# Weighed values and context turned by VectorE in blocks of 32 rows, with every second head in a group

## The chip, the cores and the metric

The kernel runs on one core of a Trainium2 chip. The metric is the device time of one execution in microseconds (us), the median of several runs. TensorE multiplies matrices, VectorE and ScalarE do elementwise work and read the results in PSUM, GpSimd does elementwise work on SBUF and issues DMAs, SyncE issues DMAs.

## What is computed

A transformer block on 4 sequences of 512 tokens of 256 columns, all in float32: layer normalisation, attention with 16 heads of 16 columns, and a mixture of 8 experts with one expert per token; both are added to the input.

```
xn = layernorm(x)
qkv = xn @ Wqkv_w.T + Wqkv_b                       # 16 heads of 16
scores = einsum('bthd,bshd->bhts', q, k) / 4
ctx = einsum('bhts,bshd->bthd', softmax(scores), v)
attention = ctx @ out_w.T + out_b
top1 = argmax(xn @ gate_weight.T)                  # capacity 320 tokens per expert
experts = combine(gelu(dispatch(xn) @ wi) @ wo)
out = x + attention + experts
```

## The kernel before

The program is written engine by engine: each engine has one queue in a fixed order, and semaphores tie the queues together. The first half (to some 210 us of the profile) normalises, projects, routes and runs the experts; it is the same before and after, but for the order in which heads are laid into `stack`. The second half is attention, and the change lies there.

Attention goes over 16 groups (g = 0 to 15) of 4 heads: 4 groups a sequence, 2 groups a pair (p = g // 2, u = g % 2). For a group there are two kinds of product, both of `stack`, each two matmuls of 512 columns into two PSUM banks:
- `scores(g, k)`, k = 0 to 7 (S0 to S7 in the text), whose exponential ScalarE writes into `probs` (L772);
- `max_scores(g + 2, c)`, c = 0 to 7 (M0 to M7), the scores of the group two ahead in the other orientation, of which VectorE takes row maxima (`reduce_max`, L959). GpSimd splits these maxima (`split_max`, its cast is L521), TensorE turns them (`turn_max`), ScalarE copies them, and a DMA lays them into `stack` as rows that the scores subtract.

The sixteen products of a group go in the order S0 M0 S1 M1 S2 M2 S3 M3 M4 S4 S5 M5 S6 M6 S7 M7 into three slots of two banks, in turn. `free_slot` holds TensorE back until the product three places earlier has been read:

```
SCORES_AT = (0, 2, 4, 6, 9, 10, 12, 14)
MAXIMA_AT = (1, 3, 5, 7, 8, 11, 13, 15)
```

Groups 14 and 15 have no maxima left to do. `weigh(g, st)` multiplies the exponentials of one quarter st of the keys with the values (`vslot`, which holds a column of ones for the row sums) into bank 6, four heads in four strips of 32 rows; the fourth quarter of a group is weighed inside the next group, in two halves, after S1 and after S2.

Before the change the weighed values leave bank 6 so: ScalarE copies them (`take_out`, `poT`), TensorE turns them by identity into bank 7 (`turn_out`), VectorE takes the reciprocal of the sums and multiplies (`normalise`, between M4 and M5), and once a pair is complete TensorE turns `ctx_sb` into bank 7 (`turn_context`), ScalarE copies it as the high part (`take_context`), VectorE subtracts for the low part (`context_low`), and TensorE projects (`project`, two halves in two groups), ScalarE copies and GpSimd adds (`accumulate`).

Of the kernel before, what the change touches and what calls it, by code (L numbers as in the profile page):

```python
# [17 lines left out]
F32 = mybir.dt.float32  # L18
# [23 lines left out]
def transformer_block(nc, x_in, wqkv_in, bqkv_in, wo_in, bo_in, gate_in, wi_in, wout_in, out):  # L42
# [43 lines left out]
    with ctx:  # L86
# [60 lines left out]
        poT, at = place("poT", [P, 2, S], F32, r_weights)  # L147
        ctx_sb, at = place("ctx_sb", [P, TB, P], F32, at)
# [5 lines left out]
        mpart, at = place("mpart", [P, 2, 2, HG * TB], F32R, at)  # L154
        rsum, at = place("rsum", [P, 2, TB, HG], F32, at)
# [97 lines left out]
        s_st, s_exp, s_pv, s_po = sem("s_st"), sem("s_exp"), sem("s_pv"), sem("s_po")  # L253
        s_pt, s_rs, s_ctx = sem("s_pt"), sem("s_rs"), sem("s_ctx")
        s_cT, s_cTh, s_cTl, s_prj = sem("s_cT"), sem("s_cTh"), sem("s_cTl"), sem("s_prj")
        s_last_po, s_last_pt, s_last_rs = sem("s_last_po"), sem("s_last_pt"), sem("s_last_rs")
# [20 lines left out]
        LAST_OUT, LAST_CONTEXT, LAST_PROJECTED = (7, 0), (1, 2), (3, 4)  # L277
# [31 lines left out]

        def head_pair(g, pr, half, is_k, rows):  # L310

            lo = half * HALF_ROWS
            return stack[lo:lo + rows, g // GPB % 2, int(is_k), g % GPB * HP + pr, :]
# [31 lines left out]
        def _(sp):  # L345
# [51 lines left out]
            def load_max(g):  # L397

                sp.wait_ge(s_mev, g + 1)
                for r in range(2):  # L400
                    for half in range(2):
                        row = half * HALF_ROWS + MAX_ROW + r
                        dst = stack[row:row + 1, g // GPB % 2, 0, g % GPB * HP:(g % GPB + 1) * HP, :].rearrange(
                            "r m (i t) -> r (m i) t", t=P)
                        src = mrow[16 * r + 8 * half:16 * r + 8 * half + 8, g % 2, :]
                        sp.dma_start(dst.bitcast(F32), src.bitcast(F32)).then_inc(d_mrow[g % 2], 16)
# [16 lines left out]
        def _(pool):  # L423
# [58 lines left out]
            def load_stack(p, sides=(0, 1)):  # L482

                b = p // 2
                for which in sides:
                    for r, part in enumerate((Q_TERMS, K_TERMS)[which]):
                        src = parts_d[b, which, part][p % 2 * P:(p % 2 + 1) * P, :].rearrange(
                            "(m h c) s -> h c m s", h=2, c=HD)
# [26 lines left out]
            def split_max(g):  # L515
# [5 lines left out]
                pool.tensor_copy(mpart[:, u, 0, :], negm[:, u, :]).then_inc(s_mhi, 1)  # L521
                pool.wait_ge(s_mhi, g + 1)
                pool.tensor_tensor(mpart[:, u, 1, :], negm[:, u, :], mpart[:, u, 0, :].bitcast(F32), ALU.subtract
                                   ).then_inc(s_msplit, 1)

            def copy_v(g):

                u = g % 2
                if g > 1:
                    pool.wait_ge(s_pv, TB * g - TB)  # L530
                b, c = divmod(g, GPB)
                src = vg[:, b * TB:(b + 1) * TB, c * HG * HD:(c + 1) * HG * HD]
                pool.tensor_copy(vslot[:, u, :, :, 0:HD], src.rearrange("p t (j c) -> p t j c", j=HG)
                                 ).then_inc(s_vslot, 1)
# [7 lines left out]
            for e in range(1, E - 1):  # L542
# [6 lines left out]
                if e == 2:  # L549
                    pool.memset(vslot[:, :, :, :, HD:HD + 1], 1.0).then_inc(s_vz, 1)  # L550
                if e == 5:
                    pool.wait_ge(s_vz, 2)
                    copy_v(0)
                    split_max(0)
# [63 lines left out]
        def _(act):  # L618
# [129 lines left out]
            def take_out(g):  # L748

                act.wait_ge(s_pv, TB * g + TB)  # L750
                if g > 1:
                    act.wait_ge(s_pt, g - 1)
                act.activation(poT[:, g % 2, :], ps[:, 6, :], ACT.Copy).then_inc(s_po, 1)  # L753

            def take_context(q):
                act.wait_ge(s_cT, q + 1)
                act.activation(ctxT_h[:], ps[:, 7, :], ACT.Copy).then_inc(s_cTh, 1)
# [19 lines left out]
            for g in range(GROUPS):  # L777
# [3 lines left out]
                if g > 0:  # L781
                    take_out(g - 1)
# [13 lines left out]
            act.wait_ge(s_pv, TB * GROUPS)  # L796
            for half, col in enumerate(halves):
                act.activation(poT[:, 1, col], ps[:, 6, col], ACT.Copy).then_inc(s_last_po, 1)
            for half, col in enumerate(halves):
                act.wait_ge(s_last_cT, half + 1)  # L800
                act.activation(ctxT_h[:, col], ps[:, LAST_CONTEXT[half], col], ACT.Copy).then_inc(s_last_high, 1)

        @block.vector
        def _(dve):
# [196 lines left out]
            def normalise(g):  # L1001
# [456 lines left out]
```

## Time and profile before

| what | value |
|---|---|
| median of 3 runs | 408.96 us (407.28 to 409.97) |
| the profiled execution | 410.47 us, span 408.0 us |
| busy in the span: TensorE, VectorE | 375.5 us (92%), 274.9 us (67%) |
| busy in the span: ScalarE, GpSimd | 257.8 us (63%), 190.6 us (47%) |

The span is what the profiler saw between the first and the last instruction; the execution's time is a little longer. Busy shares are averages over stages with different limits. In rows of the profile PE is TensorE, DVE VectorE, ACT ScalarE, POOL GpSimd; L959 is line 959 of the kernel; a row with xN stands for N instructions in a row.

### The profile page before, as it was taken

Reading aid. Unit: us, or ns where it says so; the run is one execution under the profiler, and the core shown is the slowest. Engines: PE = TensorE matmul, PEld = TensorE weight load, DVE = VectorE, ACT = ScalarE, POOL = GpSimd, SP = SyncE. Lnnn points to the kernel's source line nnn. Section 1 sums busy time; section 2 is a strip of 40 time slices with the busy share of each in tenths; the row PEclk is TensorE's granted clock in tenths of the full one; section 3 lists DMA queues with packets and bytes.
Section 4 is the critical chain, followed back from the end, with each engine's and each line's share of the span. In section 5 each row is a group of like instructions: output and inputs, shape, how many; then the busy total and the mean of one; then the engine's idle time right before and its main releaser. Section 6 shows DMA issues by size and latency. Waiting matters only on the chain.

```text
span 408.0 us, 6755 instructions
## 1 busy us (share of the span) xinstructions
PE 375.5 (92%) x2569; PEld 249.6 (61%) x2569; DVE 274.9 (67%) x364; ACT 257.8 (63%) x348; POOL 190.6 (47%) x264
## 2 busy tenths in 40 slices
PE   7698995999999999999989999999999999999982
PEld 6577784999989889899953334334444443443331
DVE  4885672437567575756667888888888988886103
ACT  1366451756738474564746778778877877797770
POOL 2304557066622527222262457756666568554120
PEclk9899997899999999999998999999999999999998
DMA  6782777996954766621143160622507161100101
GB/s 221 224 342 91 257 273 263 339 317 188 256 190 137 212 181 199 208 70 70 35 112 83 55 157 2 147 64 79 134 4 155 53 152 60 40 15 2 55 1 51
DMA packets 35947, 56.02 MB, mean 137 GB/s; under 512 B 4350, under 2 KB 22796, under 8 KB 35916
## 3 DMA queue, kind: packets, MB, share of 16 engines
q1 hardware_dynamic: 27344, 34.22, 25.4%
q0 software_dynamic: 7344, 20.20, 18.9%
q10 hardware_dynamic: 1228, 1.19, 0.9%
q8 instruction: 20, 0.33, 0.4%
q14 instruction: 11, 0.09, 0.1%
HBM read 37.37 MB, written 17.83 MB: 135 GB/s over the span
## 4 chain that ended last, share of the span: by engine, by line
PE 66%; DVE 15%; ACT 6%; DMA 4%; issue 4%; POOL 2%; SPq 0%; ACTq 0%; DVEq 0%
PE ps L1327 13%; PE ps L1067 11%; PE ps L1069 9%; PE ps L1068 9%; PE ps L1205 9%; PE ps L1062 7%; PE ps L1311 7%; DVE negm L959 6%; DVE wi_l L911 2%; POOL slots_scratch L464 2%; ACT probs L772 2%; DMA acc<-in_L_attn_hidden_states 1%; DMA stack<-mrow 1%; DVE hidden L985 1%; DMA slots_scratch<-xn,to_slot 1%
## 5 line engine op out<-in xcount | busy, mean ns | idle before, releaser
L959 DVE TENSOR_REDUCE negm<-ps 128x2 f32<-128x1024 f32 x128 | 153.4, 1223 | 37.0 <-PE ps L1205 36.3
L772 ACT ACTIVATE probs<-ps 128x1024 f32<-128x1024 f32 x128 | 126.9, 1023 | 42.1 <-PE ps L1311 40.6
L454 POOL TENSOR_TENSOR wo_l<-raw_wo,wo_h 128x1024 fp32r<-128x1024 f32 x16 | 39.3, 2458 | 77.4 <-ACT wo_h L654 77.3
L1327 PE MATMUL ps<-probs,vslot 128*32 128x512 f32 (+1 forms) x640 | 72.2, 524 | 2.6 <-ACT poT L753 2.5
L1205 PE MATMUL ps<-stack 48*128 48x512 f32 x256 | 60.3, 466 | 2.7 <-DVE negm L959 1.1
L985 DVE TENSOR_TENSOR hidden<-g,hidden 128x640 fp32r<-128x640 f32 x32 | 33.4, 1045 | 42.5 <-ACT hidden L723 42.5
L1311 PE MATMUL ps<-stack 50*128 50x512 f32 x256 | 54.4, 444 | 3.6 <-DVE negm L959 3.4
L492 POOL DMA_DIRECT2D stack<-parts_scratch x96 | 48.9, 522 | 1.5 <-PE ps L1069 1.3
L1205 PEld LDWEIGHTS ps<-stack 48*128 48x128 f32 x256 | 24.1, 185 | 36.2 <-DVE negm L959 14.1
L1067 PE MATMUL ps<-xdT_h,wi_h 128*128 128x320 f32 x128 | 42.0, 328 | 1.7 <-DVE xdT_l L916 1.7
L1311 PEld LDWEIGHTS ps<-stack 50*128 50x128 f32 x256 | 24.1, 187 | 30.4 <-issue 12.7
L1067 PE MATMUL ps<-hidden,wo_h 128*128 128x320 f32 x128 | 41.6, 325 | 0.0
L582 POOL TENSOR_TENSOR acc<-prj,acc 128x512 f32<-128x512 f32 x14 | 17.9, 1278 | 49.3 <-ACT prj L763 49.3
L1068 PE MATMUL ps<-xdT_h,wi_l 128*128 128x320 f32 x128 | 40.7, 318 | 0.0
L1069 PE MATMUL ps<-xdT_l,wi_h 128*128 128x320 f32 x128 | 40.7, 318 | 0.0
L1069 PE MATMUL ps<-hidden,wo_h 128*128 128x320 f32 x128 | 39.6, 309 | 0.0
L1068 PE MATMUL ps<-hidden,wo_l 128*128 128x320 f32 x128 | 39.5, 309 | 0.0
L717 ACT ACTIVATE g<-ps 128x640 f32<-128x640 f32 x32 | 22.6, 706 | 25.3 <-PE ps L1069 24.7
L1327 PEld LDWEIGHTS ps<-probs,vslot 128*32 128x32 f32 x640 | 12.9, 108 | 25.0 <-issue 19.7
L464 POOL DMA_INDIRECT slots_scratch<-xn,to_slot x16 | 16.7, 1045 | 23.2 <-DVE to_slot L907 18.9
L1067 PEld LDWEIGHTS ps<-xdT_h,wi_h 128*128 128x128 f32 x128 | 25.1, 196 | 3.1 <-issue 3.1
L1067 PEld LDWEIGHTS ps<-hidden,wo_h 128*128 128x128 f32 x128 | 24.0, 188 | 3.2 <-issue 2.7
(157 smaller groups left out, 628.9 us busy)
## 6 DMA issues: line engine op xcount, KB each, us to landing
stack<-parts_scratch POOLq DMA_DIRECT2D x96, 128.0 KB, 3.4
raw_wi<-in_L_ffn_wi SPq DMA_DIRECT2D x16, 512.0 KB, 4.8
raw_wo<-in_L_ffn_wo SPq DMA_DIRECT2D x16, 512.0 KB, 4.9
parts_scratch<-parts SPq DMA_DIRECT2D x16, 512.0 KB, 5.1
slots_scratch<-zeros POOLq DMA_DIRECT2D x1, 2560.0 KB, 15.4
acc<-in_L_attn_hidden_states SPq DMA_DIRECT2D x4, 512.0 KB, 5.1
expert_rows_scratch<-y_rows SPq DMA_DIRECT2D x8, 256.0 KB, 2.1
out<-acc SPq DMA_DIRECT2D x3, 512.0 KB, 2.9
```

The source lines that it names most:

```text
L454: pool.tensor_tensor(piece(k, wi_l, wo_l), piece(k, raw_wi, raw_wo), piece(k, wi_h, wo_h).bitcast(F32), ALU.subtract).then_inc(w_lo[k], 1)
L492: pool.dma_start(dst.bitcast(F32), src[half]).then_inc(d_stack[p % 4], 16)
L772: act.activation(probs[:, st, HP * pr:HP * pr + HP, :], ps[:, 2 * slot:2 * slot + 2, :], ACT.Exp, scale=SCALE).then_inc(s_exp, 1)
L959: dve.tensor_reduce(negm[:, g % 2, c:HG * TB:8], ps[:, slot:slot + 2, :], AX_X, ALU.max, negate=True).then_inc(s_red, 1)
L985: dve.tensor_tensor(hidden[:, tiles, LOW, :], g32[:, j % 2, :, :], hidden[:, tiles, HIGH, :].bitcast(F32), ALU.subtract).then_inc(s_gl, 1)
L1062: return pe.transpose(dst, src, identity)
L1067: pe.matmul(dst, wh, xh, start=first, stop=False)
L1068: pe.matmul(dst, wl, xh, start=False, stop=False)
L1069: return pe.matmul(dst, wh, xl, start=False, stop=last)
L1205: last = pe.matmul(ps[:, 2 * slot + half, :], head_pair(g, pr, half, False, MAX_ROW)[:, t * P:(t + 1) * P], head_pair(g, pr, half, True, M ...
L1311: last = pe.matmul(ps[:, 2 * (at % 3) + half, :], head_pair(g, pr, half, True, ROWS)[:, st * P:(st + 1) * P], head_pair(g, pr, half, False ...
L1327: last = pe.matmul(ps[32 * j:32 * j + 32, 6, col], vslot[:, u, st, j, :], probs[:, st, j, col], start=(st == 0), stop=(st == TB - 1 and ha ...
```

## The change

VectorE turns blocks of 32 x 32 itself. A group's bank 6 holds four heads in four strips of 32 rows, 512 tokens wide; a VectorE transpose of every 32 x 32 block puts tokens on rows, with the 32 columns of a strip beside each other. To have the context of eight heads in the strips again after the second transpose, group u = 0 of a pair keeps its values in the strip's first 16 columns, u = 1 in the last 16, and so a group takes every second head (`first_pair`, `copy_v`, the layouts of `stack` and of the maxima). VectorE then takes the reciprocal of the sums (one column of each strip) and multiplies, now from SBUF, and transposes `ctx_sb` back when a pair is complete. TensorE's `turn_out` and `turn_context` and ScalarE's `take_out` are gone. `take_context` reads SBUF. `context_low` moves to GpSimd, ahead of its other work in odd groups; for the last pair it stays on VectorE.

```
-        poT, at = place("poT", [P, 2, S], F32, r_weights)
-        ctx_sb, at = place("ctx_sb", [P, TB, P], F32, at)
+        turned, at = place("turned", [P, S // 32, 32], F32, r_weights)
+        ctx_sb, at = place("ctx_sb", [P, S // 32, 32], F32, at)
+        ctxT, at = place("ctxT", [P, S], F32, at)
...
+        def first_pair(g):
+
+            return g % GPB // 2 * HG + g % 2
...
+            def context_low(q):
+
+                pool.wait_ge(s_cTh, q + 1)
+                pool.tensor_tensor(ctxT_l[:], ctxT[:], ctxT_h[:].bitcast(F32), ALU.subtract).then_inc(s_cTl, 1)
...
+                if u == 1 and p >= 1:
+                    context_low(p - 1)
                 if g in GATHER_AT:
...
-                if g > 0:
-                    take_out(g - 1)
                 if g + 1 < GROUPS:
                     turn_max(g + 1)
...
-            def normalise(g):
+            def turn_out(g):
 
                 u = g % 2
+                dve.wait_ge(s_pv, TB * g + TB)
+                if g > 0:
+                    dve.wait_ge(s_ctx, g)
+                dve.transpose(turned[:].rearrange("p b c -> p (b c)"), ps[:, 6, :]).then_inc(s_pt, 1)
                 dve.wait_ge(s_pt, g + 1)
-                rows = ps[:, 7, :].rearrange("p (i j c) -> p i j c", i=TB, j=HG)
-                dve.reciprocal(rsum[:, u], rows[:, :, :, HD]).then_inc(s_rs, 1)
-                dve.wait_ge(s_rs, g + 1)
+                sums = turned[:, :, 0] if u else turned[:, :, HD]
+                dve.reciprocal(rsum[:, u], sums).then_inc(s_rs, 1)
...
+                cols = slice(u * HD, (u + 1) * HD)
+                dve.tensor_tensor(ctx_sb[:, :, cols], turned[:, :, cols], rsum[:, u].unsqueeze(2).to_broadcast([P, S // 32, HD]),
                                   ALU.mult).then_inc(s_ctx, 1)
...
+            def turn_context(q):
+
+                dve.wait_ge(s_ctx, 2 * q + 2)
+                if q > 0:
+                    dve.wait_ge(s_cTh, q)
+                    dve.wait_ge(s_cTl, q)
+                dve.transpose(ctxT[:], ctx_sb[:].rearrange("p b c -> p (b c)")).then_inc(s_cT, 1)
...
-                    if g % 2 and g > 1 and c == 0:
-                        context_low(g // 2 - 1)
                     if g == 0 and c == 0:
                         rows_back(E - 1)
-                    if g > 0 and c == 4:
-                        normalise(g - 1)
...
+                    if g > 0 and c == 1:
+                        turn_out(g - 1)
+                    if g > 1 and g % 2 == 0 and c == 6:
+                        turn_context(g // 2 - 1)
...
                     if g > 0:
-                        pe.wait_ge(s_po, g)
+                        pe.wait_ge(s_pt, g)
...
-                if g > 0:
-                    if g + 1 < GROUPS:
-                        pe.wait_ge(s_mev, g + 2)
-                    else:
-                        pe.wait_ge(s_cTl, p)
-                    turn_out(g - 1)
                 max_scores(g + 2, 4)
...
                 if u == 1 and p >= 1:
-                    pe.wait_ge(s_ctx, g)
+                    pe.wait_ge(s_cTl, p)
...
-                if u == 0 and p >= 1:
-                    if p >= 2:
-                        pe.wait_ge(s_prj, 2 * p - 2)
-                    turn_context(p - 1)
                 weigh(g, 2)
```

At the end of the program the last group's values go the same way in two halves: transpose, reciprocal, multiplication and transpose of the first half, then of the second, all on VectorE, then ScalarE's high parts and VectorE's low parts, then the projection.

VectorE's queue from the first maximum of one group to the first of the next (negm are the maxima, ctx_sb the scaled context, rsum the reciprocals), before, over an odd and an even group:

```order
L959 TENSOR_REDUCE negm<-ps 128x2 [waits s_msplit,s_smax]
L1017 TENSOR_TENSOR ctxT_l<-ps,ctxT_h 128x512 [waits s_cTh]
L959 TENSOR_REDUCE negm<-ps 128x2 [waits s_smax] x4
L1006 RECIPROCAL rsum<-ps 128x16 [waits s_pt]
L1011 TENSOR_TENSOR ctx_sb<-ps,rsum 128x4x64 [waits s_cT,s_rs]
L959 TENSOR_REDUCE negm<-ps 128x2 [waits s_smax] x3
L959 TENSOR_REDUCE negm<-ps 128x2 [waits s_msplit,s_smax]
L959 TENSOR_REDUCE negm<-ps 128x2 [waits s_smax] x4
L1006 RECIPROCAL rsum<-ps 128x16 [waits s_pt]
L1011 TENSOR_TENSOR ctx_sb<-ps,rsum 128x4x64 [waits s_rs]
L959 TENSOR_REDUCE negm<-ps 128x2 [waits s_smax] x3
```

The same engine and place in the changed kernel, over an even group and the first rows of the next:

```order
L963 TENSOR_REDUCE negm<-ps 128x2 [waits s_msplit,s_smax]
L963 TENSOR_REDUCE negm<-ps 128x2 [waits s_smax]
L1011 STREAM_TRANSPOSE turned<-ps 128x512 [waits s_ctx,s_pv]
L1014 RECIPROCAL rsum<-turned 128x16 [waits s_pt]
L1019 TENSOR_TENSOR ctx_sb<-turned,rsum 128x16x16 [waits s_rs]
L963 TENSOR_REDUCE negm<-ps 128x2 [waits s_smax] x5
L1028 STREAM_TRANSPOSE ctxT<-ctx_sb 128x512 [waits s_cTl,s_cTh,s_ctx]
L963 TENSOR_REDUCE negm<-ps 128x2 [waits s_smax]
L963 TENSOR_REDUCE negm<-ps 128x2 [waits s_msplit,s_smax]
L963 TENSOR_REDUCE negm<-ps 128x2 [waits s_smax]
```

Reciprocal and multiplication moved from behind the fifth reduction to behind the second, with a transpose ahead of them; a second transpose stands behind the seventh reduction; the subtraction for the low part is gone.

TensorE's queue from the second half of the fourth weighing (256 columns) on, before:

```order
L1327 MATMUL ps<-probs,vslot 32x256 x4
L1205 MATMUL ps<-stack 128x512 x2
L1311 MATMUL ps<-stack 128x512 x2
L1205 MATMUL ps<-stack 128x512 x2
L1327 MATMUL ps<-probs,vslot 32x512 x4
L1062 MATMUL ps<-ident,poT 128x128 x4
L1205 MATMUL ps<-stack 128x512 x2
L1311 MATMUL ps<-stack 128x512 x4
L1327 MATMUL ps<-probs,vslot 32x512 x4
L1205 MATMUL ps<-stack 128x512 x2
```

And in the changed kernel (L1221 are maxima, L1327 scores, L1345 weighings there):

```order
L1345 MATMUL ps<-probs,vslot 32x256 x4
L1221 MATMUL ps<-stack 128x512 x2
L1327 MATMUL ps<-stack 128x512 x2
L1221 MATMUL ps<-stack 128x512 x2
L1345 MATMUL ps<-probs,vslot 32x512 x4
L1221 MATMUL ps<-stack 128x512 x2
L1327 MATMUL ps<-stack 128x512 x4
L1345 MATMUL ps<-probs,vslot 32x512 x4
L1221 MATMUL ps<-stack 128x512 x2
```

The four turns of `poT` between the first weighing of the group and M4 are gone; the rest stands as it stood.

## Rows read from the trace of the kernel before

**Rows 1.** Busy time of each engine in one stretch, most of groups 1 to 13

```profile
core 0: us, PE busy (x) PEld busy (x) DVE busy (x) ACT busy (x) POOL busy (x), PEclk, DMA share, GB/s
225.20:374.60 149.40, 145.09 (x1072) 60.71 (x1070) 132.37 (x134) 116.06 (x145) 93.89 (x133) 1.00 0.32 75
```

**Rows 2.** TensorE in order of time in group 6: start, duration, what

```profile
280.28 0.51 PE L1311 MATMUL ps<-stack 50*128 50x512 f32 x2 [0.31 <-DVE negm L959]
280.72 0.64 PE L1327 MATMUL ps<-probs,vslot 128*32 128x256 f32 x8
281.29 0.50 PE L1205 MATMUL ps<-stack 48*128 48x512 f32 x2
...
282.17 0.64 PE L1327 MATMUL ps<-probs,vslot 128*32 128x256 f32 x8
...
284.78 0.66 PE L1062 MATMUL ps<-ident,poT 128*128 128x128 f32 x4
...
286.27 1.06 PE L1327 MATMUL ps<-probs,vslot 128*32 128x512 f32 x8
287.26 0.50 PE L1205 MATMUL ps<-stack 48*128 48x512 f32 x2
...
288.83 0.50 PE L1205 MATMUL ps<-stack 48*128 48x512 f32 x2
```

**Rows 3.** VectorE in the same group; in brackets its idle time and what ended it

```profile
277.87 3.49 DVE L959 TENSOR_REDUCE negm<-ps 128x2 f32<-128x1024 f32 x3 [0.35 <-PE ps L1205]
281.83 1.23 DVE L959 TENSOR_REDUCE negm<-ps 128x2 f32<-128x1024 f32 x1 [0.47 <-PE ps L1205]
283.28 2.36 DVE L959 TENSOR_REDUCE negm<-ps 128x2 f32<-128x1024 f32 x2 [0.22 <-PE ps L1205]
...
287.05 0.25 DVE L1006 RECIPROCAL rsum<-ps 128x16 f32<-128x16 f32 x1
287.34 0.42 DVE L1011 TENSOR_TENSOR ctx_sb<-ps,rsum 128x256 f32<-128x256 f32 x1
...
289.37 2.36 DVE L959 TENSOR_REDUCE negm<-ps 128x2 f32<-128x1024 f32 x2 [0.33 <-PE ps L1205]
```

**Rows 4.** GpSimd in order of time: the cast that marks a group's last reduction

```profile
221.75 0.20 POOL L521 CAST mpart<-negm 128x16 fp32r<-128x16 f32 x1 [6.38 <-DVE negm L959]
...
374.64 0.20 POOL L521 CAST mpart<-negm 128x16 fp32r<-128x16 f32 x1 [0.83 <-DVE negm L959]
```

**Rows 5.** Groups of VectorE's instructions by shape: busy us, mean ns

```profile
L976 DVE COPY y_rows<-ps 128x512 f32<-128x512 f32 x8 | 5.5, 683 | 0.0
L1017 DVE TENSOR_TENSOR ctxT_l<-ps,ctxT_h 128x512 fp32r<-128x512 f32 x7 | 4.8, 682 | 4.6 <-ACT ctxT_h L757 4.6
```

**Rows 6.** An expert's subtraction on VectorE (minimum/median/maximum ns), and GpSimd beside it

```profile
L985 DVE TENSOR_TENSOR hidden<-g,hidden x32: 811/826/2103, 73.0 to 200.9; 128x640 fp32r<-128x640 f32 x32
...
162.10 1.59 DVE L985 TENSOR_TENSOR hidden<-g,hidden 128x640 fp32r<-128x640 f32 x1 [0.67 <-ACT hidden L723]
...
160.61 2.41 POOL L454 TENSOR_TENSOR wo_l<-raw_wo,wo_h 128x1024 fp32r<-128x1024 f32 x1 [2.60 <-ACT wo_h L654]
```

**Rows 7.** GpSimd in order of time in group 7, where it combines

```profile
292.58 1.89 POOL L569 TENSOR_TENSOR xn<-xn,weight 128x1024 f32<-128x1024 f32 x1
294.56 2.38 POOL L572 TENSOR_TENSOR acc<-acc,xn 128x1024 f32<-128x1024 f32 x1
...
301.72 1.29 POOL L582 TENSOR_TENSOR acc<-prj,acc 128x512 f32<-128x512 f32 x1 [2.26 <-ACT prj L763]
```

**Rows 8.** ScalarE in groups 14 and 15, and from the last weighing to the projection

```profile
379.86 2.86 ACT L772 ACTIVATE probs<-ps 128x1024 f32<-128x1024 f32 x3 [1.30 <-PE ps L1311]
...
385.44 2.86 ACT L772 ACTIVATE probs<-ps 128x1024 f32<-128x1024 f32 x3 [0.83 <-PE ps L1311]
...
391.12 2.86 ACT L772 ACTIVATE probs<-ps 128x1024 f32<-128x1024 f32 x3 [1.41 <-PE ps L1311]
...
396.98 0.66 ACT L798 ACTIVATE poT<-ps 128x256 f32<-128x256 f32 x2 [0.43 <-PE ps L1327]
...
399.85 0.39 PE L1067 MATMUL ps<-woT_h,ctxT_h 128*128 128x256 f32 x1 [0.49 <-DVE ctxT_l L1041]
```

More of the change, by code:

```diff
@@ L274, in transformer_block @@
         N_QK = B * QK_TILES
[L277 removed]
+        LAST_PROJECTED = (3, 4)
         MAXED = GROUPS - 2
@@ L399, in load_max @@
                 sp.wait_ge(s_mev, g + 1)
-                for r in range(2):
+                for pr in range(HP):
                     for half in range(2):
[L402 to L406, printed above, removed]
+                        row = half * HALF_ROWS + MAX_ROW
+                        dst = stack[row:row + 2, g // GPB % 2, 0, first_pair(g) + 2 * pr, :].rearrange("r (i t) -> r i t", t=P)
+                        at = 2 * TB * (HP * half + pr)
+                        sp.dma_start(dst.bitcast(F32), mrow[at:at + 2 * TB, g % 2, :].bitcast(F32)).then_inc(d_mrow[g % 2], 16)
             load_max(0)
@@ L1031, in _ @@
+            halves = [(slice(0, S // 2), slice(0, S // 64)), (slice(S // 2, S), slice(S // 64, S // 32))]
+            dve.wait_ge(s_pv, TB * GROUPS)
+            dve.wait_ge(s_ctx, GROUPS - 1)
+            dve.wait_ge(s_cTh, PAIRS - 1)
+            dve.wait_ge(s_cTl, PAIRS - 1)
+            for half, (col, blocks) in enumerate(halves):
+                dve.transpose(turned[:, blocks].rearrange("p b c -> p (b c)"), ps[:, 6, col]).then_inc(s_last_pt, 1)
                 dve.wait_ge(s_last_pt, half + 1)
-                rows = ps[:, LAST_OUT[half], half * S // 2:(half + 1) * S // 2].rearrange("p (i j c) -> p i j c", i=2, j=HG)
@@ L1038, in _ @@
-            for half in range(2):
-                col = slice(half * S // 2, (half + 1) * S // 2)
+                dve.tensor_tensor(ctx_sb[:, blocks, HD:], turned[:, blocks, HD:],
+                                  rsum[:, 1, blocks].unsqueeze(2).to_broadcast([P, S // 64, HD]), ALU.mult).then_inc(s_last_ctx, 1)
+                dve.wait_ge(s_last_ctx, half + 1)
+                dve.transpose(ctxT[:, col], ctx_sb[:, blocks].rearrange("p b c -> p (b c)")).then_inc(s_last_cT, 1)
+            dve.wait_ge(s_op, 2 * PAIRS - 2)
@@ L1325, in weigh @@
                 col = slice(0, S) if half is None else slice(half * S // 2, (half + 1) * S // 2)
[L1326 to L1328 removed]
+                for pr in range(HP):
+                    for side in range(2):
+                        j = pr + 2 * side
+                        last = pe.matmul(ps[32 * j:32 * j + 32, 6, col], vslot[:, u, st, j, :], probs[:, st, HP * pr + side, col],
+                                         start=(st == 0), stop=(st == TB - 1 and half == 1))
                 if half != 0:
                     last.then_inc(s_pv, 1)
[L1332 to L1342 removed]
             def project(q, half, bank=7):
```

101 lines of the change are left out of this document (34 added, 67 removed).

## The prediction

> **What bounds the kernel now.** I read the windows first, then the order of time of one group of heads, then the marks that repeat once a group. In a stretch that holds nearly all of the thirteen attention groups in which maxima and the changed steps meet (1 to 13), TensorE is busy 145.09 of 149.40 us and VectorE 132.37, at a granted clock of 1.00 (the 2.4 GHz level) [rows 1]. So the sums say TensorE, but with VectorE only 11% from full. The order of time shows how the two hang together. Scores (S0 to S7) and maxima (M0 to M7) of a group share three slots, each a pair of PSUM banks; `free_slot` lets TensorE fill a slot only when its use three places earlier has been read, by ScalarE (an exponential) or by VectorE (a reduction). TensorE is never more than three uses ahead, so a reduction that comes late stops it soon. Today VectorE sits idle 0.47 us before M1 and 0.22 before M2 [rows 3], because TensorE, with its turns by identity, is the late one. The thirteen groups take 374.64 - 221.75 = 152.89 us, by the cast that GpSimd does when a group's last reduction has ended [rows 4].
>
> **The change part by part.**
>
> *TensorE* loses four turns of the weighed values per group, and four of the context per pair of groups: 13 + 6 = 19 sets at 0.66 us [rows 2], 12.5 us of its work in the stretch.
>
> *VectorE* gets, in each group, `turn_out` between M1 and M2: a transpose of 128x512 out of PSUM, a reciprocal, a multiplication. It had reciprocal and multiplication before, but between M4 and M5, where they lay beside the wait for M5: 287.34 + 0.42 ends at 287.76, and M5's product, issued at 287.26 [rows 2, 3], needs 0.54 to be ready (281.29 to 281.83). They cost nothing there; in the new place nothing hides them. The transpose is not in the trace. The nearest row is a copy of the same shape out of PSUM, 0.683 us [rows 5]; the ends are 0.60 (that row less the 0.08 by which one VectorE instruction overlaps the next) and 1.23 (a reduction over twice the elements [rows 3]). I take 0.68. The Trainium skill ("VectorE: DVE Perf Modes", "The three transpose paths") states 311 ns for a 128x128 bf16 transpose on VectorE; with 384 more columns at the 1.02 ns a column between 0.42 for 256 [rows 3] and 0.683 for 512 [rows 5] my estimate from that page is 0.70, and the sum would be 0.4 us higher; no row of before shows such a transpose. `turn_out` is then 0.68 + 0.04 + 0.25 + 0.04 + 0.34 = 1.35 us up to the start of M2 (0.04 is the hop from reciprocal to multiplication, 0.34 the multiplication less the overlap). In every even group from 2 on `turn_context` adds a transpose between M6 and M7, 0.60 with the overlap, and `context_low` (0.68, odd groups [rows 5]) goes to GpSimd.
>
> *The ring.* I follow one group from the end of one last reduction to the next, by what each step waits for in the new order: the slot is free and S1 starts, 0.05; S1, then the fourth weighing's first half, then M1, 1.01 (280.28 to 281.29); M1 ready, 0.54; M1 reduced and VectorE free, 1.13 (a pair takes 2.36, one 1.23); `turn_out` 1.35 (its input, the second half at 282.17 + 0.64 = 282.81, is there before M1's reduction leaves VectorE, 282.96); M2 and M3 reduced, 2.36; S5, whose slot M3 held, 0.05 + 0.44; weighing, M5, S6, projection up to M6, 2.56 (286.27 to 288.83); M6 ready, 0.54; M6 and M7 reduced, 2.36 [rows 2, 3]. That is 12.39 us; in an even group 0.60 more, 12.99. Without `turn_out` the same ring is 11.04, under today's 11.76 a group (152.89 / 13): so today it is hidden under TensorE's own work, and with it the ring is what bounds. Seven odd and six even groups make 7 x 12.39 + 6 x 12.99 = 164.7; in groups 1 and 2 there is no projection and M6 follows M5's reduction, 0.44 sooner each, so 163.8. Against 152.89: **+10.9 us**. S5 to the weighing may be 0.30 rather than 0.44, which would take 1.8 off. TensorE's 12.5 us turn into waiting.
>
> *GpSimd.* `context_low` stands first in odd groups. Nearest row: a GpSimd addition of two SBUF tiles of this shape, 1.29 us [rows 7]. Behind it in the queue are the gather or the three combining passes, `accumulate`, `split_max` and `copy_v`. GpSimd stands idle 2.26 before `accumulate` even in a combining group [rows 7], so 1.29 fits; and the projection needs the low part some 8.6 us after the last reduction, while it is done about 2.2 after. Cost nothing; with that cover gone it would be 1.29 in six groups. But the multiplication now reads two SBUF tiles. In the expert stage a VectorE subtraction of two SBUF tiles took 1.59 us at 162.10 where the median is 0.826, while a GpSimd instruction ran from 160.61 to 163.02 [rows 6]: it ended 0.67 after GpSimd did. The Trainium skill ("SBUF — State Buffer", "Who interferes with whom") says that a VectorE instruction with two SBUF inputs fully blocks behind a GpSimd one that reads SBUF; that row agrees with it. In groups 3, 7, 11 and 13 the first combining pass starts 0.85 after the last reduction today (292.58; the pair from 289.37 ends at 291.73) and would start at 2.14 and end at 4.03 [rows 3, 7]; the multiplication is due 3.74 after it (0.05 + 1.01 + 0.54 + 1.13, then 1.01 of `turn_out`). Wait 0.3, four times: **+1.2 us**; the ends are 0 and one whole second pass, 2.38.
>
> *ScalarE* loses a copy per group. In the stretch it is busy 116.06 of 149.40 us [rows 1] and not on the ring; no gain there. Its context copy now waits for `turn_context`; the next group's first exponential is queued behind it and M1 needs that: copy and exponential, some 1.6 us, begin 1.1 before the last reduction ends and so end 0.5 after it; M1 is issued 1.06 after. Nothing, with 0.5 to spare.
>
> *The last two groups* have no maxima. There ScalarE's exponentials are the limit, broken by three idles of 1.30, 0.83 and 1.41 [rows 8]: it copies the weighed values after three exponentials, TensorE may weigh only then, and the next scores come late; the middle one follows the context turn. With VectorE idle there, `turn_out` is done before the copy would have begun. I take the idles away, **-3.5 us** (ends: 0, and 4.9 with two copies of 0.66, as the row of 396.98, gone as well). After the last weighing, ScalarE's start to the first projection is 396.98 to 399.85, 2.87 us [rows 8]; the new chain is, per half, transpose 0.42 (as the multiplication over 256 columns [rows 3]), reciprocal 0.25 at most, multiplication 0.29 (0.42 less 128 columns at 1.02 ns), transpose 0.42 and three hops of 0.04, 1.5, twice less an overlap, then the low part 0.42: 3.3. **+0.4 us**.
>
> Sum: 10.9 + 1.2 - 3.5 + 0.4 = +9.0 us. The profiled execution took 410.47 (span 408.0), so it would take 419.5; against the median of 408.96 that is **418.0 us**. Anything within 1% (4 us) is what this kernel's measurement can't tell from no change.
>
> **The rivals.**
>
> *Faster: the sums rule, and VectorE has the room.* For: VectorE's work in the stretch would be 132.37 + 13 x 0.68 + 6 x 0.60 - 6 x 0.68 = 140.7, TensorE's 132.6. With today's 3% of idle (149.40 / 145.09) on the fuller one the stretch is 144.9, 4.5 less; with -3.1 at the end, 401.4 us. Against: the place between M1 and M2, and the three slots. It decides for this if `turn_out` takes less than about 1.35 - 9.0 / 13 = 0.66 us on the ring, and its reciprocal and multiplication alone are 0.67.
>
> *Same: VectorE's idle swallows it.* The waits of 0.47 before M1 and 0.22 before M2 [rows 3] are TensorE's lateness; if TensorE, relieved, has M1 ready earlier, 13 x 0.69 = 9.0 comes back: 409 us. Against: M1 waits for S1, whose slot the last reduction frees, so the first 0.47 stays.
>
> *Slower still.* Either the transpose costs its upper end, 0.55 x 19 = 10.4 more (428 us), or GpSimd's second pass catches the multiplication in four groups, some 2.1 x 4 = 8.3 more (426 us): it needs the multiplication to be due 0.3 us later than I reckon.
>
> *The change not doing what it says* would be heads that land in other rows; the order of heads adds no instruction and costs no time either way.
>
> **How the numbers follow.** Forecast 0.60 (its own range 413.5 to 423: the S5 step, the end, a few tenths on the transpose), faster 0.15, same 0.13, slower still 0.12. Low end: 406 keeps most of "same" and leaves "faster" out; high end: 426 takes in the transpose at about 1.1 or the second pass in four groups. Faster by over 1% 0.16, within 1% 0.14, slower by over 1% 0.70.
>
> **What would show it.** In the changed profile: a group (cast to cast) of 12.4 us odd and 13.0 even; TensorE with waits on VectorE's reductions before M4 and S5, its busy share falling from 97% to near 81% in the stretch; VectorE idle before M5 and M1 yet busy about 86%; the transpose near 0.68; multiplications over 0.42 in groups 3, 7, 11 and 13 alone; and the last two groups 3 to 4 us shorter. I am wrong if TensorE does not wait before M4, if the transpose is far from 0.68, or if the granted clock leaves 1.00 because TensorE pauses.

## The result: 414.91 us, slower

The changed kernel takes 414.91 us (median of 4, 414.45 to 415.73) beside 408.12 for the kernel before on the same chip (median of 4, 406.37 to 409.97): 1.0159 of its time, 95% interval 1.0120 to 1.0199. The interval leaves out 1, so it is slower, by about 2%. The profiled execution took 415.06 us, span 413.3. Once more, beside other runs: 416.55 against 407.71, 1.0211 (1.0167 to 1.0254). The medians and ranges below are over fast executions, those within 1.5% of the fastest of their kernel, which leaves out three: 430.81 and 431.70 of the kernel with the low part back on VectorE, and 444.72 of the third kernel with the transpose twice.

Over most of groups 1 to 13, busy times of the engines and the granted clock (answers to [rows 1]):

```profile
core 0: us, PE busy (x) PEld busy (x) DVE busy (x) ACT busy (x) POOL busy (x), PEclk, DMA share, GB/s
222.50:383.70 161.20, 138.11 (x996) 52.63 (x994) 138.94 (x147) 112.18 (x131) 101.72 (x139) 1.00 0.28 70
```

TensorE went from 97% of the stretch to 85.7%, VectorE from 89% to 86.2%; neither is full, and the clock stayed at 1.00. The chain between them is the bound. GpSimd's cast after a group's last reduction (answers to [rows 4]; the first and the last mark enclose the thirteen groups):

```profile
218.99 0.20 POOL L526 CAST mpart<-negm 128x16 fp32r<-128x16 f32 x1 [4.94 <-DVE negm L963]
...
281.76 0.20 POOL L526 CAST mpart<-negm 128x16 fp32r<-128x16 f32 x1 [0.83 <-DVE negm L963]
...
294.76 0.20 POOL L526 CAST mpart<-negm 128x16 fp32r<-128x16 f32 x1 [1.43 <-DVE negm L963]
...
307.27 0.20 POOL L526 CAST mpart<-negm 128x16 fp32r<-128x16 f32 x1 [0.83 <-DVE negm L963]
...
383.76 0.20 POOL L526 CAST mpart<-negm 128x16 fp32r<-128x16 f32 x1 [0.82 <-DVE negm L963]
```

Thirteen groups take 164.77 us; the even group 6 takes 13.00, the odd group 7 12.51. In order of time, VectorE in group 6 and the start of group 7 (answers to [rows 3]):

```profile
283.29 1.23 DVE L963 TENSOR_REDUCE negm<-ps 128x2 f32<-128x1024 f32 x1 [0.46 <-PE ps L1221]
284.43 0.71 DVE L1011 STREAM_TRANSPOSE turned<-ps 128x512 f32<-128x512 f32 x1
285.17 0.25 DVE L1014 RECIPROCAL rsum<-turned 128x16 f32<-128x16 f32 x1
285.45 0.43 DVE L1019 TENSOR_TENSOR ctx_sb<-turned,rsum 128x256 f32<-128x256 f32 x1
285.80 3.48 DVE L963 TENSOR_REDUCE negm<-ps 128x2 f32<-128x1024 f32 x3
290.17 1.23 DVE L963 TENSOR_REDUCE negm<-ps 128x2 f32<-128x1024 f32 x1 [0.89 <-PE ps L1221]
291.74 1.23 DVE L963 TENSOR_REDUCE negm<-ps 128x2 f32<-128x1024 f32 x1 [0.35 <-PE ps L1221]
292.88 0.70 DVE L1028 STREAM_TRANSPOSE ctxT<-ctx_sb 128x512 f32<-128x512 f32 x1
...
298.18 0.25 DVE L1014 RECIPROCAL rsum<-turned 128x16 f32<-128x16 f32 x1
298.53 0.44 DVE L1019 TENSOR_TENSOR ctx_sb<-turned,rsum 128x256 f32<-128x256 f32 x1
```

And TensorE's waits in the same stretch:

```profile
287.07 0.50 PE L1221 MATMUL ps<-stack 48*128 48x512 f32 x2 [0.73 <-DVE negm L963]
...
288.20 0.50 PE L1327 MATMUL ps<-stack 50*128 50x512 f32 x2 [0.39 <-DVE negm L963]
288.63 1.07 PE L1345 MATMUL ps<-probs,vslot 128*32 128x512 f32 x8
...
294.75 0.50 PE L1327 MATMUL ps<-stack 50*128 50x512 f32 x2 [0.89 <-DVE negm L963]
```

VectorE does `turn_out` without a gap, so the reductions behind it come later, and TensorE waits for reductions before M4 (0.73), S5 (0.39) and the next S1 (0.89); VectorE in its turn waits for TensorE's products before M5 (0.89), M6 (0.35) and M1 (0.46). Each waits for the other in turn: this is the ring of the prediction, and "ring theory" in the expectations means its sum. ScalarE in groups 14 and 15, and TensorE's first product of the last projection (answers to [rows 8]):

```profile
387.78 2.86 ACT L779 ACTIVATE probs<-ps 128x1024 f32<-128x1024 f32 x3 [0.57 <-PE ps L1327]
...
392.41 3.81 ACT L779 ACTIVATE probs<-ps 128x1024 f32<-128x1024 f32 x4
396.41 2.86 ACT L779 ACTIVATE probs<-ps 128x1024 f32<-128x1024 f32 x3 [0.20 <-PE ps L1327]
```

```profile
405.54 0.39 PE L1083 MATMUL ps<-woT_h,ctxT_h 128*128 128x256 f32 x1 [3.34 <-DVE ctxT_l L1057]
```

Idles of 1.30, 0.83 and 1.41 have become 0.57, 0 and 0.20. From the last mark to the span's end it takes 29.54 us, where it took 408.0 - 374.64 = 33.36.

### The profile page after: what moved, and what is told of

Same layout as the page of the kernel before. It is cut to its first block, busy times and chain, and to the rows that moved or that the text cites. A ratio compares the mean times of both kernels' runs of the same rounds, so it can differ in the third digit from the quotient of the medians.

```text
span 413.3 us, 6576 instructions
## 1 busy us (share of the span) xinstructions
PE 363.9 (88%) x2473; PEld 238.9 (58%) x2473; DVE 283.7 (69%) x383; ACT 252.3 (61%) x331; POOL 199.0 (48%) x272
## 4 chain that ended last, share of the span: by engine, by line
PE 54%; DVE 28%; issue 8%; ACT 4%; DMA 3%; POOL 2%; DVEq 0%; ACTq 0%
DVE negm L963 14%; PE ps L1083 12%; PE ps L1085 10%; PE ps L1084 10%; PE ps L1345 8%; PE ps L1221 6%; PE ps L1327 6%; PE ps L1078 3%; DVE turned L1011 2%; DVE wi_l L915 2%; POOL slots_scratch L468 2%; DMA acc<-in_L_attn_hidden_states 1%; DVE ctx_sb L1019 1%; DVE ctxT L1028 1%; DMA slots_scratch<-xn,to_slot 1%
## 5 line engine op out<-in xcount | busy, mean ns | idle before, releaser
L963 DVE TENSOR_REDUCE negm<-ps 128x2 f32<-128x1024 f32 x128 | 151.8, 1218 | 39.6 <-PE ps L1221 39.5
L458 POOL TENSOR_TENSOR wo_l<-raw_wo,wo_h 128x1024 fp32r<-128x1024 f32 x16 | 38.3, 2402 | 78.5 <-ACT wo_h L666 78.5
L1345 PE MATMUL ps<-probs,vslot 128*32 128x512 f32 (+1 forms) x640 | 71.4, 518 | 1.1 <-DVE turned L1011 0.5
L1327 PE MATMUL ps<-stack 50*128 50x512 f32 x256 | 57.5, 451 | 14.1 <-DVE negm L963 14.1
L1221 PE MATMUL ps<-stack 48*128 48x512 f32 x256 | 59.8, 462 | 11.3 <-DVE negm L963 10.9
L1221 PEld LDWEIGHTS ps<-stack 48*128 48x128 f32 x256 | 24.1, 184 | 52.8 <-DVE negm L963 36.4
L1327 PEld LDWEIGHTS ps<-stack 50*128 50x128 f32 x256 | 23.7, 184 | 48.5 <-DVE negm L963 30.1
L1345 PEld LDWEIGHTS ps<-probs,vslot 128*32 128x32 f32 x640 | 13.1, 107 | 22.6 <-issue 17.6
```

What stands on the lines that cost most here:

```text
L458: pool.tensor_tensor(piece(k, wi_l, wo_l), piece(k, raw_wi, raw_wo), piece(k, wi_h, wo_h).bitcast(F32), ALU.subtract).then_inc(w_lo[k], 1)
L963: dve.tensor_reduce(negm[:, g % 2, c:HG * TB:8], ps[:, slot:slot + 2, :], AX_X, ALU.max, negate=True).then_inc(s_red, 1)
L1221: last = pe.matmul(ps[:, 2 * slot + half, :], head_pair(g, pr, half, False, MAX_ROW)[:, t * P:(t + 1) * P], head_pair(g, pr, half, True, M ...
L1327: last = pe.matmul(ps[:, 2 * (at % 3) + half, :], head_pair(g, pr, half, True, ROWS)[:, st * P:(st + 1) * P], head_pair(g, pr, half, False ...
L1345: last = pe.matmul(ps[32 * j:32 * j + 32, 6, col], vslot[:, u, st, j, :], probs[:, st, HP * pr + side, col], start=(st == 0), stop=(st == ...
```

## The experiments

**The kernel before once more**, unchanged, for a second profile.

> The kernel before once more, for a second profile. In the first, group 0 ran at a granted clock of 0.88 and took 15.35 us, against 13.96 in the changed kernel, whose code is the same there, and everything ahead of it ended 1.4 us later. If both are scatter between executions, they need not come again here, while the thirteen groups take 152.9 again within some tenths, and the last part 33.4.

408.88 us, span 406.1. Its first and last mark:

```profile
219.38 0.20 POOL L521 CAST mpart<-negm 128x16 fp32r<-128x16 f32 x1 [4.96 <-DVE negm L959]
...
372.76 0.20 POOL L521 CAST mpart<-negm 128x16 fp32r<-128x16 f32 x1 [0.85 <-DVE negm L959]
```

The first mark now comes at 219.38 instead of 221.75, group 0 takes 13.94, the thirteen groups 153.38, the last part 33.3. So the first part differs between executions by over 2 us, 1.4 of it in group 0, whose granted clock was 0.89 in the first profile and 1.00 in this one. The changed kernel shows both too: its group 0 took 13.96 us, and 15.34 in its second profile. The groups and the end repeat within 0.5. Against this profile the change costs 164.77 - 153.38 = +11.4 in the groups and 29.5 - 33.3 = -3.8 at the end, -0.4 ahead of them: +7.2, as the spans (413.3 - 406.1).

**Scaling moved behind M4, and the bias moved on GpSimd.** Two kernels; the second has both edits. "The lock" here and below is the wait of a VectorE instruction with two SBUF inputs for a GpSimd pass.

```
                 dve.transpose(turned[:].rearrange("p b c -> p (b c)"), ps[:, 6, :]).then_inc(s_pt, 1)
+
+            def scale_out(g):
+
+                u = g % 2
                 dve.wait_ge(s_pt, g + 1)
...
+                    if g > 0 and c == 4:
+                        scale_out(g - 1)
```

> One part moved: the transpose of the weighed values stays behind M1's reduction, reciprocal and multiplication go behind M4's reduction, into VectorE's idle time before M5 (0.89 us in the profile of the changed kernel). VectorE's work is the same. Ring theory: 0.04 + 0.25 + 0.04 + 0.34 = 0.67 us leave the ring in each of 13 groups, -8.7 us against the changed kernel's 414.9, so 406.2, if nothing blocks the multiplication in its new place. The lock (a VectorE instruction with two SBUF inputs waits for a GpSimd one): in groups 3, 7, 11 and 13 the multiplication now falls into GpSimd's addition of the bias (301.34 to 303.73 in group 7) and would wait some 1.7 us, of which 0.2 lie in the idle time left: +1.5 four times, 412. Rival, the sums rule (VectorE is simply too full): no change, 415, since its work is the same.

```
                     combine(COMBINE_AT.index(g))
-                    add_bias(COMBINE_AT.index(g))
+                if g + 1 in COMBINE_AT:
+                    add_bias(COMBINE_AT.index(g + 1))
```

> As the kernel with reciprocal and multiplication behind M4, and GpSimd's addition of the bias moved out of groups 3, 7, 11 and 13 to the start of groups 2, 6, 10 and 12. If the lock is what holds the multiplication in its new place: no wait in the combining groups, 406.2, some 6 us under that kernel. If there is no lock there, the two take the same time. Rival, the sums rule: 415.

413.08 us (412.14 to 417.35) and 406.34 (404.80 to 408.77), 1.0123 (1.0078 to 1.0169) and 0.9944 (0.9915 to 0.9973) of the kernel before. With the bias out of the way the ring's sum is met (406.2 was reckoned): groups of 11.64 odd and 12.24 even. Only group 12 took 12.63: there the moved bias, held up behind GpSimd's gather, met the multiplication after all, which took 1.64 us. VectorE's work is the same as in the changed kernel, so the sums rival is out. With the bias left in group 7, VectorE and then GpSimd of the first kernel:

```profile
299.34 0.23 DVE L1018 RECIPROCAL rsum<-turned 128x16 f32<-128x16 f32 x1
299.68 2.18 DVE L1023 TENSOR_TENSOR ctx_sb<-turned,rsum 128x256 f32<-128x256 f32 x1
```

```profile
296.68 2.37 POOL L582 TENSOR_TENSOR acc<-acc,xn 128x1024 f32<-128x1024 f32 x1
299.19 2.38 POOL L516 TENSOR_TENSOR acc<-acc,bias 128x1024 f32<-128x1024 f32 x1
```

The same in the second kernel:

```profile
296.51 0.23 DVE L1019 RECIPROCAL rsum<-turned 128x16 f32<-128x16 f32 x1
296.84 0.42 DVE L1024 TENSOR_TENSOR ctx_sb<-turned,rsum 128x256 f32<-128x256 f32 x1
```

```profile
293.84 2.37 POOL L582 TENSOR_TENSOR acc<-acc,xn 128x1024 f32<-128x1024 f32 x1
299.36 1.29 POOL L592 TENSOR_TENSOR acc<-prj,acc 128x512 f32<-128x512 f32 x1 [3.15 <-ACT prj L771]
```

The multiplication that falls into GpSimd's pass takes 2.18 us instead of 0.42 and ends at 301.86, 0.29 after the pass; it costs the group 1.0 us (12.64 against 11.64) and the next 0.1. The Trainium skill ("SBUF — State Buffer", "Who interferes with whom") says that a VectorE instruction with two SBUF inputs and a GpSimd one that reads SBUF exclude each other for a whole instruction; these rows agree but for 0.13 us, as the multiplication needs 0.42 and ends 0.29 after the pass. Four times 1.1 is 4.5 of the 6.7 between the medians. In the first kernel's profile, group 12 also took 16.94 us at a granted clock of 0.67; how much of the rest that is in other executions is not known.

**The low part back on VectorE.**

```
-                if u == 1 and p >= 1:
-                    context_low(p - 1)
...
+                    if g % 2 and g > 1 and c == 0:
+                        context_low(g // 2 - 1)
```

(GpSimd's call goes, VectorE's comes, behind M0's reduction.)

> The changed kernel with one part undone: the context's low part is on VectorE again, in odd groups behind M0's reduction, and GpSimd is rid of 1.28 us at the head of odd groups. VectorE gets 0.68 us where it is idle 0.46 before M1: +0.2 in seven odd groups, +1.4. The lock: GpSimd's combining passes start 1.28 us earlier in groups 3, 7, 11 and 13, so the second pass (297.5 to 299.9 in group 7, by the rows of the changed kernel) lies over the multiplication, due at 298.7, which would end 0.3 after that pass instead of at 299.1: +1.1 four times, +4.4; together 420.7. Rival without the lock: 416.3.

427.06 us (median of 4, 424.36 to 430.67) beside 409.17 for the kernel before: 6 more than reckoned, and the lock struck elsewhere. VectorE and then GpSimd in group 7:

```profile
300.20 2.25 DVE L1026 TENSOR_TENSOR ctxT_l<-ctxT,ctxT_h 128x512 fp32r<-128x512 f32 x1
...
304.60 0.43 DVE L1012 TENSOR_TENSOR ctx_sb<-turned,rsum 128x256 f32<-128x256 f32 x1
```

```profile
300.01 1.89 POOL L574 TENSOR_TENSOR xn<-xn,weight 128x1024 f32<-128x1024 f32 x1
301.98 2.68 POOL L577 TENSOR_TENSOR acc<-acc,xn 128x1024 f32<-128x1024 f32 x1
```

The subtraction itself, two SBUF inputs too, met the first pass: 2.25 us, ending 0.55 after that pass; the multiplication, so delayed, then came clear of the second. Combining groups take 14.10 instead of 12.5, 1.6 four times; other odd groups 12.56. That is 6.6 of the 8.8 by which its thirteen groups (173.57) exceed the changed kernel's; 2.2 are one group at a lower clock, in windows of that group (columns as in the windows of the changed kernel):

```profile
244.00:251.00 7.00, 4.74 (x37) 1.58 (x37) 6.86 (x8) 3.95 (x5) 6.38 (x6) 0.97 0.01 2
251.00:257.00 6.00, 5.68 (x22) 2.31 (x23) 3.65 (x4) 2.58 (x3) 1.34 (x1) 0.50 0.00 0
```

TensorE, busy 4.74 of 7 us ahead, was then granted 0.50 (the 1.2 GHz level) for 6 us. In the other executions of this kernel the mean clock was lower still (0.945 to 0.958, 0.966 in this one, 0.980 to 0.984 in the changed kernel), so that clock is the likely rest of the 427; no run isolates it.

**The transpose twice**, as a dose on VectorE, which is a known amount of added work; then with TensorE's waits filled by eight turns; then with GpSimd out of the way.

```
+                dve.transpose(turned[:].rearrange("p b c -> p (b c)"), ps[:, 6, :]).then_inc(s_twice, 1)
+                dve.wait_ge(s_twice, g + 1)
                 dve.transpose(turned[:].rearrange("p b c -> p (b c)"), ps[:, 6, :]).then_inc(s_pt, 1)
```

> The transpose of the weighed values is done twice in each group, the second time after the first has ended; nothing else changes. Ring theory: 0.71 + 0.03 us more on the ring in 13 groups, +9.6 us, and some tenths in groups 14 and 15 at most: 424.5 against 414.9. Rival, VectorE has room (it is idle 14% of the stretch, 1.7 us a group): absorbed, 415 to 416.

448.70 us (448.07 to 450.60), 1.0999 (1.0955 to 1.1043). The ring's part is there: odd groups at full clock take 13.22, 0.72 more, even ones 13.75. But 33.8 is 24 more than it gives. Two causes show in the trace: multiplications of 2.12, 1.31, 2.14 and 2.12 us in the four combining groups, as the multiplication, now later, met GpSimd's second pass, and a granted clock under 1.00 in six groups. The last part is 3.1 longer too (32.65 against 29.54), at a mean clock of 0.81 against 0.89. Groups 5, 6 and 7:

```profile
277.50:290.70 13.20, 10.99 (x79) 4.23 (x79) 11.33 (x13) 8.53 (x11) 7.22 (x9) 1.00 0.14 41
290.70:307.10 16.40, 14.55 (x77) 5.69 (x79) 11.90 (x13) 9.09 (x11) 8.21 (x17) 0.71 0.48 116
307.10:324.60 17.50, 15.03 (x79) 5.71 (x77) 12.43 (x12) 8.72 (x10) 9.82 (x8) 0.70 0.05 15
```

Group 6 does not combine. Its multiplication is short, TensorE's waits are the ring's, and still the granted clock is 0.50 (the 1.2 GHz level) from about 298 to 308:

```profile
295.17 0.42 DVE L1022 TENSOR_TENSOR ctx_sb<-turned,rsum 128x256 f32<-128x256 f32 x1
```

```profile
294.99 1.06 PE L1348 MATMUL ps<-probs,vslot 128*32 128x512 f32 x8 [0.72 <-DVE turned L1014]
...
296.78 0.50 PE L1224 MATMUL ps<-stack 48*128 48x512 f32 x2 [0.72 <-DVE negm L964]
...
297.91 0.79 PE L1330 MATMUL ps<-stack 50*128 50x512 f32 x2 [0.39 <-DVE negm L964]
```

So the clock can fall without the lock. In group 5 waits of 0.73, 0.80 and 0.39 did not bring it down; what decides between the two is not shown.

```
                 weigh(g, 0)
+                if 1 <= g <= 13:
+                    pe.wait_ge(s_mev, g + 2)
+                    for i in range(2 * TB):
+                        turn(ps[:, 7, i % TB * P:(i % TB + 1) * P], ident[:], ident[:])
```

> The kernel that does the transpose of the weighed values twice took 448.7 us, 24 more than the ring theory gave, and in its profile the granted clock was 0.70 to 0.90 in six of its thirteen groups. Here it also gets, in groups 1 to 13, eight turns of 128x128 by identity on TensorE between the first weighing of the group and M4, where TensorE would wait about 1.5 us: their results are read by nobody. If the clock fell because TensorE stood waiting, the turns hold it up and the ring alone is left: 424.5 to 426. If the clock falls for another reason, or the second transpose costs more than its 0.74 us by itself: 448, or more with TensorE's added work.

440.29 us (436.80 to 441.98). More work for TensorE made the kernel 8.4 us faster: its waits did cost clock. In the profile (of the fastest of them) eleven of the thirteen groups go at full clock. Among these, the combining groups 3 and 11 take 14.93 against 13.23 (the lock, 1.7); groups 7 and 13, at 0.90, take 16.4. It did not come down to 424.5 because the lock was left in it, which the expectation forgot, and some loss of clock.

```
                 pool.wait_ge(d_gather[b], 16 * TB)
+                pool.wait_ge(s_ctx, COMBINE_AT[b])
```

(in `combine`, and the earlier bias as above)

> The transpose of the weighed values twice, as in the run that took 448.7 us, but GpSimd out of the way: its combining passes wait until the multiplication of the same group is done, and the addition of the bias stands in the even group ahead. If what that run had over the ring theory was the lock (four multiplications of 2.13 us instead of 0.43) and the loss of clock behind those stops: no multiplication over 0.45, odd groups 13.2 us and even ones 13.7, thirteen groups 174.4 (164.8 + 9.6), 425 to 427 us. If the second transpose makes TensorE's waits long enough to lose clock by themselves: groups of 14 to 16 us remain in the combining and other groups alike, 435 or more.

432.26 us (median of 6, 428.94 to 434.76; its profile is of an execution of 444.72, from which only single instructions and groups at full clock are read here). Multiplications take 0.42 to 0.43 but for one of 2.69 that met the moved bias; groups at full clock take 13.2 and 13.75. So the lock and the clock lost behind it were worth 16.4 of the 33.8, the ring's dose 9.6. The last 6 to 8 us are most likely clock that falls without a lock, as in group 6 above: the mean granted clock of these six executions was 0.958 to 0.973, beside 0.974 to 0.982 in the changed kernel. No profile shows in which groups.

**A dose on TensorE**: four turns in the changed kernel, where the old ones stood (the fence above with TB for 2 * TB), in two sets of runs, the second beside the changed kernel.

> TensorE gets back, in groups 1 to 13, four turns of 128x128 by identity between the first weighing of the group and M4, where the four turns stood before the change; they turn the identity into bank 7 and nobody reads them. 0.66 us of TensorE's work a group. Ring theory: TensorE waits 0.73 us there for the reduction of M2, so the turns fill that wait: 0 to +1 us, 415 to 416. Rival, TensorE's work still bounds: +0.66 in 13 groups, +8.6, 423.5.

> The kernel with four turns by identity in groups 1 to 13 once more, beside the changed kernel on the same chip. Its thirteen groups took 164.76 us in its profile, as in the changed kernel (164.77), but its median was 417.6 against 414.9. If that was scatter between chips or executions: within 1 us of the changed kernel here. If TensorE's added work costs something outside the ring: 2.5 us more again.

> The changed kernel once more, on the same chip as the others of this call: 415, groups of 12.5 and 13.0 us. It is what the kernel with TensorE's added load is to be compared with.

The first set gave 417.58 us (416.36 to 418.08), 1.6 over the expectation's upper end, with thirteen groups of 164.76 us in the profile against 164.77. The second gave 415.69 (414.92 to 416.73) beside 416.55 (415.15 to 417.80) of the changed kernel itself: no cost. The 2.7 of the first set were scatter between sets. So 8.6 us of TensorE's work are free here: it does not bound.

**A copy back on ScalarE** in groups 14 and 15.

```
+                if g >= GROUPS - 2:
+                    act.wait_ge(s_pv, TB * g)
...
+                    act.activation(spare[:], woT_h[:].rearrange("p k d -> p (k d)").bitcast(F32), ACT.Copy).then_inc(s_po, 1)
...
+                    if g >= GROUPS - 2:
+                        pe.wait_ge(s_po, g - GROUPS + 3)
```

(The copy stands behind three exponentials, the wait at the head of the group's first weighing. The second `if` takes over the `else` of the one ahead of it, so groups 1 to 13 wait again for what group 0 has waited for already; they take 164.82 us, no more than before.)

> In groups 14 and 15 alone ScalarE gets a copy of 128x512 again (from a weight tile, not from PSUM) where it copied the weighed values before the change: behind three exponentials, when the last weighing of the group before is done; the group's first weighing waits for it. If the last part became shorter because that copy had delayed weighing and the next scores: two copies of 0.62 and most of the idle time that was there (1.30 and 1.41 before, 0.57 and 0.20 after) come back, +2.5 to +3.2 us, 417.5 to 418. If it became shorter because TensorE has eight turns fewer there: the copies' own 1.24 us at most.

419.15 us (416.79 to 420.07), 2.6 over the changed kernel. In its profile the last part takes 415.0 - 383.71 = 31.3, 1.75 more; ScalarE there:

```profile
388.37 2.86 ACT L781 ACTIVATE probs<-ps 128x1024 f32<-128x1024 f32 x3 [0.71 <-PE ps L1334]
...
395.71 0.69 ACT L794 ACTIVATE spare<-woT_h 128x512 f32<-128x512 f32 x1
...
398.14 2.86 ACT L781 ACTIVATE probs<-ps 128x1024 f32<-128x1024 f32 x3 [0.83 <-PE ps L1334]
```

The copies return, and of the idle time 0.14 and 0.63. So the copy explains about half of the 3.8: the remaining idle time (1.30 - 0.71, 0.83, 1.41 - 0.83; 2.0 together) is left for the turns that TensorE no longer does there; no run undid those alone. The median is as the theory had it, the profile lies between the two.

**A version that beats both**: late scaling, early bias, and the context turned in two halves where VectorE is idle.

```
-                    if g > 1 and g % 2 == 0 and c == 6:
-                        turn_context(g // 2 - 1)
+                    if g > 1 and g % 2 == 0 and c == 5:
+                        turn_context(g // 2 - 1, 0)
+                    if g > 2 and g % 2 and c == 0:
+                        turn_context(g // 2 - 1, 1)
```

(ScalarE's `take_context` follows the odd group's second exponential, GpSimd's `context_low` its combining.)

> On top of the kernel with late scaling and early bias: the transpose of the scaled context, which stood between M6 and M7 in even groups, is done in two halves, the first behind M5's reduction in the even group (VectorE idle 0.35 us before M6), the second behind M0's reduction in the next odd group (idle 0.46 before M1); ScalarE's context copy follows there behind the second exponential, GpSimd's low part behind the combining passes. Ring theory: the 0.63 us leave the ring of seven even groups but for some 0.1, so even groups take 11.65 to 11.75 instead of 12.23: -3 to -3.5 us, 403. Rival, TensorE is by now the bound or the later low part holds the projection up: 406, no change.

403.48 us (401.18 to 404.15; 403 reckoned), 0.9849 of the kernel before (0.9811 to 0.9887). Odd and even groups alike now take 11.64 to 11.66, but for group 1 (11.32) and group 12 (12.35), where the bias again met the multiplication (1.60 us). VectorE around the start of odd group 7:

```profile
291.53 0.43 DVE L1034 STREAM_TRANSPOSE ctxT<-ctx_sb 128x256 f32<-128x256 f32 x1
292.08 1.23 DVE L964 TENSOR_REDUCE negm<-ps 128x2 f32<-128x1024 f32 x1
293.22 0.71 DVE L1012 STREAM_TRANSPOSE turned<-ps 128x512 f32<-128x512 f32 x1
293.85 3.45 DVE L964 TENSOR_REDUCE negm<-ps 128x2 f32<-128x1024 f32 x3
297.22 0.23 DVE L1019 RECIPROCAL rsum<-turned 128x16 f32<-128x16 f32 x1
297.56 0.42 DVE L1024 TENSOR_TENSOR ctx_sb<-turned,rsum 128x256 f32<-128x256 f32 x1
298.20 1.23 DVE L964 TENSOR_REDUCE negm<-ps 128x2 f32<-128x1024 f32 x1 [0.21 <-PE ps L1231]
```

The idle time of 0.46 before M1 is taken by half a transpose, that before M5 by the scaling. The change's arithmetic was sound; its place on the ring was what cost.

## Why the prediction held, and where it did not

Forecast 418.0, measured 414.91. The change cost +6.8 by the medians and +7.2 by the spans (against the second profile of before), instead of +9.0; another 0.8 is the base, as the median of before was 408.96 in the runs first shown and is 408.12 with a fourth. Of the 1.8 between 9.0 and 7.2, 0.7 lies in the groups, 0.7 at the end and 0.4 ahead of both. The groups came out right by luck in part: ring and lock together were forecast at 163.8 + 1.2 = 165.0 us and took 164.77, but the ring was 0.9 too small in it and the lock 1.1 too large.

- **The ring**, +10.9 forecast: it is what bounds, by the waits in turn, by the free dose on TensorE, and by the dose on VectorE that cost in full in groups at full clock. Even groups take 13.00 to 13.02 (12.99), odd ones 12.47 to 12.51 (12.39). The S5 step is 0.43 (288.20 to 288.63), so the 0.44 was right and the doubt of 0.30 was not. What was under-sized are the odd groups, by 0.1: the transpose takes 0.709 (L1011, mean of 15) rather than 0.68, and the hop to the multiplication 0.10 in odd groups rather than 0.04 (298.43 to 298.53; it waits on two semaphores there, and whether that is why was not tested). Groups 1 and 2 took 12.10 and 12.68 instead of 11.95 and 12.55. By this profile the groups took 164.77 - 163.8 = 1.0 more than the ring's sum. The estimate of 0.70 drawn from the Trainium skill ("VectorE: DVE Perf Modes", "The three transpose paths") was nearer than mine from the copy.
- **The lock**, +1.2 forecast, about 0.1 measured: this step failed in its size. Multiplications in groups 3, 7, 11 and 13 take 0.44 against 0.42 to 0.43. The place was right: the one of group 7 began at 298.53, and GpSimd's pass (296.80, 1.90 long) ended at 298.70. But I charged the whole distance to the pass's end as a wait, and the runs show that a held multiplication ends 0.29 after the pass, though it needs 0.42; here it would have ended 0.25 after it anyway (298.53 + 0.42 = 298.95). It was held for a few hundredths. Where it comes 0.7 us later, in the kernel with the transpose twice, it meets the second pass and is held for 1.7.
- **GpSimd's low part at no cost**: right, and better than that. Undoing it cost some 12 us (427.06 against 414.91), 8.8 of it in the groups of the profile, where the subtraction and the combining passes then meet and the clock falls once.
- **The end**, -3.5 and +0.4 forecast, -3.8 measured. The chain to the projection is 3.27 (402.27 to 405.54; 3.3 reckoned), but from the last exponential's end to the span's end it takes 12.62 in both kernels: the 0.4 came back behind it. Here two misses cancel: of the idle time of 3.54 that was to go, 0.77 stayed (0.57 and 0.20), while two copies of 0.62, which the forecast left in, went from ScalarE's queue as well. And only about half of the gain goes back to the reason given, the copy.
- **The first part**, 0 forecast, -2.8 in the profiles first compared: scatter, as the second profile shows.
- **Shares**: VectorE 86% as forecast, TensorE 85.7 instead of 81. I had taken the turns' 12.5 us off its busy time, which fell only by 145.09 - 138.11 = 7.0. This step missed because rows that overlap count once. Before, the next product began 0.59 after a set of turns of 0.66 (284.78 and 285.37), 0.07 nineteen times. And S4 and S5 were one run of 0.63 there (285.71) where they now stand apart, 0.40 (287.41) and 0.50 (288.20), as S5 waits: the same 204 matmuls of the scores fill 45.88 us instead of 42.49. Together that is 4.7 of the 5.5.

*Faster* needed `turn_out` under 0.66 us on the ring. The experiments turn that into a test: with only the transpose left there, 406.3; with the context's transpose off it too, 403.5, near that rival's 401.4. *Same* failed where it was argued to: the idle time before M1 is still 0.46. So the prediction's first reading of that time, that TensorE is late there by its turns, does not hold, and its second one does, that M1 waits for S1. *Slower still* by a caught pass was priced at 2.1 a group; where the transpose done twice brings it about, it is 1.7 at full clock (14.93 against 13.23), and then some clock.

## What to carry to other kernels

Where two engines hand a few buffers to and fro, price a new instruction by the place it takes in the ring of waits: both engines were at 86% here, and yet a reciprocal and a multiplication of 0.7 us cost 8.6 us in one place and nothing three reductions later, once GpSimd's bias was out of the way. Before moving work to an instruction with two SBUF inputs on VectorE, lay GpSimd's long passes beside it in time; the meeting is settled by tenths of a microsecond. Moving either one can avoid it, but look at every group: the moved bias was met in group 12.

## What was not expected of the hardware

- A VectorE instruction held by a GpSimd one ended 0.29 us after it where it needs 0.42, and 0.55 after it where it needs 0.68: both as if let go 0.13 before GpSimd's recorded end. GpSimd is slowed too: its pass beside the subtraction's end took 2.68 instead of 2.38.
- Waits of TensorE that follow from a slower VectorE can cost clock on top: granted 0.50 for 3 to 13 us at a time (about 10 in group 6 of the kernel with the transpose twice, 13 in groups 11 and 12 of the one with late scaling alone). A dose of 9.6 us cost 33.8 with the lock that it ran into, and turns on TensorE whose results nobody reads won back 8.4.
